# Reordering slot writes, expert choice, norms and two subtractions in the body of a decoder layer

## The diff under test

The eight slot writes of a sequence on GpSimd, issued in one go at step 23, go out in four pairs at steps 7, 15, 23 and 31. The two subtractions that form the low parts of queries and context move from VectorE to GpSimd. The choice of groups moves from behind the weighted values to a place ahead of the second cross rows, and the choice of experts from between the two projection adds to a place right behind those rows. The next tokens' norm on ScalarE moves from step 15 to step 18, its sums behind it, and its transposition ahead of that of the second norm (steps 25 and 26). The token weights move up behind the statistics of the second norm, the second cross output ahead of the split of the normalized tokens, and the shared steps held for the second phase ahead of the cross step that they followed.

```diff
@@ -337,11 +337,12 @@
         AT_QUERY = (-1, -1, -1, 1)
         AT_CONTEXT, AT_THIRD, AT_LOGITS, AT_TANH = 7, (11, 13), (20, 21), 22
         AT_SELF = (17, 18, 19, 21, 22, 24, 25, 27)
-        AT_HALF, AT_ROWS, AT_SLOTS = 17, 29, 23
+        AT_HALF, AT_ROWS = 17, 29
+        AT_SLOTS = (7, 15, 23, 31)
         STEPS = {v: [v] for v in range(26)} | {30: [26], 31: [27]}
         HELD = [[28, 29], [30, 31]]
         LEAD = 5
-        AT_OUT, AT_NORM, AT_FIRST = 20, 25, 28
+        AT_OUT, AT_NORM, AT_FIRST = 20, 26, 25
         XU = 32
         XW = XU // 2
         AU = 8
@@ -541,24 +542,31 @@
                     for t in range(2):
                         op = nc.gpsimd.tensor_tensor(tile(k, t), tile(k, t), bo_s[:], ALU.add)
                     op.then_inc(s["bo_added"], 1)
-                def tokens_to_slots(k):
-                    pool.wait_ge(s["slot_ready"], k - 1)
-                    if k == 2:
-                        pool.wait_ge(s["init_out"], 16)
-                    nc.gpsimd.tensor_copy(sdat[:, :, 0].rearrange("p (t k) -> p t k", t=2),
-                                          token[:, bass.ds(k * 2 - 4, 2)].unsqueeze(2).broadcast_to([P, 2, TOPK])
-                                          ).then_inc(s["sdat_ready"], 1)
-                    hold(pool, s["sdat_ready"], k - 1)
-                    for c in range(2 * TOPK):
+                def tokens_to_slots(k, part):
+                    if part == 0:
+                        pool.wait_ge(s["slot_ready"], k - 1)
+                        if k == 2:
+                            pool.wait_ge(s["init_out"], 16)
+                        nc.gpsimd.tensor_copy(sdat[:, :, 0].rearrange("p (t k) -> p t k", t=2),
+                                              token[:, bass.ds(k * 2 - 4, 2)].unsqueeze(2).broadcast_to([P, 2, TOPK])
+                                              ).then_inc(s["sdat_ready"], 1)
+                        hold(pool, s["sdat_ready"], k - 1)
+                    for c in range(part * 2, part * 2 + 2):
                         nc.gpsimd.indirect_dma_start(
                             slot_table, bass.IndirectOffsetOnAxis(ap=slot_u[:, c:c + 1], axis=0), sdat[:, c, :], None,
                             bounds_check=NE * CAP - 1, oob_is_err=False).then_inc(s["sc_out"], 16)
 
+                if a:
+                    pool.wait_ge(s["q_hi"], k + 1)
+                    nc.gpsimd.tensor_tensor(ql, qf, qh.bitcast(F32), ALU.subtract).then_inc(s["q_split"], 1)
                 for v in range(XU):
+                    if a and v == AT_CONTEXT + 6:
+                        pool.wait_ge(s["c_mid"], k + 1)
+                        nc.gpsimd.tensor_tensor(kp[2], kr, kp[1], ALU.subtract).then_inc(s["c_split"], 1)
                     for i in pieces_ending(k, v):
                         shared_out(i)
-                    if k > 2 and v == AT_SLOTS:
-                        tokens_to_slots(k - 1)
+                    if k > 2 and v in AT_SLOTS:
+                        tokens_to_slots(k - 1, AT_SLOTS.index(v))
                 if n:
                     norm_scale(1, k + 2)
                     norm_shift(1, k + 2)
@@ -569,7 +577,8 @@
                     norm_shift(3, k)
 
                 if k == B + 1:
-                    tokens_to_slots(k)
+                    for part in range(len(AT_SLOTS)):
+                        tokens_to_slots(k, part)
 
             pool.wait_ge(s["sc_out"], B * 2 * TOPK * 16)
             pool.wait_ge(s["xnd_out"], B * 16)
@@ -781,12 +790,12 @@
                 if x:
                     for v in range(LEAD + AU, XU):
                         cross(v)
-                        if n and v == 15:
+                        if n and v == 18:
                             norm_apply(1, k + 1, xn1)
-                        if n and v == 16:
+                        if n and v == 19:
                             token_sums(k + 1, 0)
                             token_sums(k + 1, 1)
-                        if n and v == 18:
+                        if n and v == 20:
                             token_sums(k + 1, 2)
                         if n and v == AT_FIRST:
                             tokens_out()
@@ -976,17 +985,9 @@
                                      cwb[:, GLOB:S].unsqueeze(1).broadcast_to([P, DC, SQ]), ALU.mult
                                      ).then_inc(s["q_scaled"], 1)
 
-                def queries_low():
-                    dve.wait_ge(s["q_hi"], k + 1)
-                    v_.tensor_tensor(ql, qf, qh.bitcast(F32), ALU.subtract).then_inc(s["q_split"], 1)
-
                 def context_rem():
                     dve.wait_ge(s["c_hi"], k + 1)
                     v_.tensor_tensor(kr, va[:, 0:S], kp[0], ALU.subtract).then_inc(s["c_rem"], 1)
-
-                def context_low():
-                    dve.wait_ge(s["c_mid"], k + 1)
-                    v_.tensor_tensor(kp[2], kr, kp[1], ALU.subtract).then_inc(s["c_split"], 1)
 
                 def self_max(u):
 
@@ -1029,25 +1030,24 @@
                         if a:
                             if v == AT_QUERY[3] + 1:
                                 queries()
-                            elif v == AT_QUERY[3] + 3:
-                                queries_low()
                             elif v == AT_CONTEXT + 3:
                                 context_rem()
-                            elif v == AT_CONTEXT + 6:
-                                context_low()
                             if v in AT_SELF:
                                 self_max(AT_SELF.index(v))
                             if v == AT_ROWS:
                                 self_rows()
                         if v == AT_HALF:
                             cross_rows(0)
+                    if a and g:
+                        choice_free()
+                        choose_groups()
                     cross_rows(1)
+                    if a and g:
+                        choose_experts()
                 else:
                     if a:
                         queries()
-                        queries_low()
                         context_rem()
-                        context_low()
                 if a:
                     if not x:
                         dve.wait_ge(s["const_moved"], 1)
@@ -1086,18 +1086,15 @@
                             link(norm_tile(1, k + 1, 1))
                         elif n and q == 2:
                             norm_stats(1)
-                    if g:
-                        choice_free()
-                        choose_groups()
                     dve.wait_ge(s["bo_added"], k + 1)
                     for t in range(2):
                         dve.wait_ge(s["wo_done"], k * 2 + t + 1)
                         link(v_.tensor_tensor(tile(k, t), tile(k, t), qa[:, t * D:t * D + D], ALU.add))
                         op = norm_tile(2, k, t)
-                        if g and t == 0:
-                            choose_experts()
                     link(op)
                     norm_stats(2)
+                    if n:
+                        token_weights(k + 1)
                     norm_apply(2, k, xn2)
 
                 def cross_out(w):
@@ -1118,6 +1115,7 @@
 
                 if x:
                     cross_out(0)
+                    cross_out(1)
                 if a:
 
                     dve.wait_ge(s["n_t"], k + 1)
@@ -1128,10 +1126,6 @@
                     v_.tensor_copy(xp[1], xr).then_inc(s["n_mid"], 1)
                     dve.wait_ge(s["n_mid"], k + 1)
                     v_.tensor_tensor(xp[2], xr, xp[1], ALU.subtract).then_inc(s["n_split"], 1)
-                if x:
-                    cross_out(1)
-                if n:
-                    token_weights(k + 1)
                 if g:
                     take_slots(k)
                 if x:
@@ -1508,11 +1502,11 @@
                     pe.wait_ge(s["xshift1_in"], k * 32)
                     pe.wait_ge(s["vx_ready"], k)
                     for v in range(LEAD):
+                        for n_ in HELD[v] if v < len(HELD) else ():
+                            shared_slot(n_)
                         if v < 2:
                             pe.wait_ge(s["x_max"], k * XU - 1 + v)
                         cross(v)
-                        for n_ in HELD[v] if v < len(HELD) else ():
-                            shared_slot(n_)
                         if v == 1:
                             cross_maxima(1)
                     if not a:
@@ -1559,6 +1553,7 @@
                         if n and v == AT_FIRST:
 
                             pe.wait_ge(s["xn1"], k + 2)
+                            pe.wait_ge(s["ln2_stats"], k + 1)
                             transpose_norm(xn1, qa, "x_t")
                     xweigh(XW - 1)
                 elif a:
```

## The program it belongs to

```python
x = x + attention(layernorm(x))         # 16 heads of 32, 4 key heads, ALiBi, a window mask, queries scaled
                                        # by sigmoid(sum(abs(x)))
x = x + cross_attention(layernorm(x), ctx)   # 32 heads of 16, 8 key heads, 256 context tokens
h = layernorm(x)
sc = sigmoid(h @ gate_w.T) + gate_bias  # 32 experts in 4 groups: best 2 groups, then best 4 experts
y = sum over the 4 chosen experts of weight * (silu(h @ w1[e]) * (h @ w3[e])) @ w2[e]   # at most 128 tokens each
x = x + y + (silu(h @ shared_gate) * (h @ shared_up)) @ shared_down
```

## Where the time went without the edit

| what | value |
|---|---|
| median of 3 runs | 1075.71 us (1073.71 to 1076.17) |
| the profiled execution | 1074.11 us, its span 1072.3 us |
| granted TensorE clock, mean | 0.935 |
| TensorE busy | 920.9 us (86%) |
| VectorE busy | 573.0 us (53%) |
| ScalarE busy | 349.1 us (33%) |
| GpSimd busy | 303.7 us (28%) |
| chain that ended last | TensorE 54%, VectorE 20%, DMA 8%, issue 7%, ScalarE 4%, GpSimd 3% |
| one steady body | 88.29 us, from the transposition of the second norm (L1178) at 257.39 to the same at 345.68 |

### One profiled run, no edit

One profiled execution on the slowest core, in us unless ns is written; L12 is line 12 of the kernel. 1 busy time (PEld: TensorE's weight loads), 2 busy tenths in 40 slices (PEclk: granted clock), 3 DMA queues, 4 the chain that ended last, 5 costly groups with the idle time before them and its releaser, 6 DMA issues.

```text
span 1072.3 us, 16193 instructions
## 1 busy us (share of the span) xinstructions
PE 920.9 (86%) x6123; PEld 561.0 (52%) x6168; DVE 573.0 (53%) x1300; ACT 349.1 (33%) x699; POOL 303.7 (28%) x306
## 2 busy tenths in 40 slices
PE   5476899898989998998898998988899899999990
PEld 4335535654754764674475475445376544444440
DVE  2334855857857774794785776585524222222220
ACT  4020055155236326325523631542610122222210
POOL 4001000120240241124024025015034245555774
PEclk9588589899999998999999999889999999999995
DMA  4902202302300410240240050045061599999742
GB/s 137 317 2 78 61 3 65 95 3 59 100 22 2 125 36 2 75 124 3 59 120 23 6 139 17 2 137 199 1 216 22 157 306 336 341 317 323 170 61 34
DMA packets 101920, 115.14 MB, mean 107 GB/s; under 512 B 12482, under 2 KB 80352, under 8 KB 101840
## 3 DMA queue, kind: packets, MB, share of 16 engines
q1 hardware_dynamic: 83908, 94.42, 28.0%
q0 software_dynamic: 14480, 16.55, 8.0%
q10 hardware_dynamic: 3456, 3.15, 1.0%
HBM read 70.90 MB, written 16.88 MB: 82 GB/s over the span
## 4 chain that ended last, share of the span: by engine, by line
PE 54%; DVE 20%; DMA 8%; issue 7%; ACT 4%; POOL 3%; SPq 2%; another core or an unknown queue 1%; POOLq 0%; DVEq 0%; ACTq 0%
PE qa L1620 5%; DVE mxx L1027 5%; DMA out<-arena,half_ids 4%; PE qa L1285 4%; PE qx L1371 4%; PE pt L1203 4%; PE qa L1203 4%; PE qa L1489 3%; ACT arena L628 3%; PE qx L1427 3%; PE vb L1438 3%; DMA out<-res,half_ids 3%; PE qx L1607 2%; PE qa L1456 2%; SPq L364 2%
## 5 line engine op out<-in xcount | busy, mean ns | idle before, releaser
L628 ACT ACTIVATE arena<-qx 128x512 f32<-128x512 f32 x256 | 148.8, 601 | 160.0 <-PE qx L1427 138.2
L1027 DVE TENSOR_REDUCE mxx<-qx 128x2 f32<-128x512 f32 x256 | 168.5, 685 | 37.7 <-PE qx L1371 35.8
L490 POOL TENSOR_TENSOR rstd<-mv,power 128x2 f32<-128x2 f32 x24 | 16.8, 701 | 449.9 <-DVE mv L855 449.9
L628 ACT ACTIVATE arena<-qa 128x512 f32<-128x512 f32 (+2 forms) x125 | 67.3, 540 | 205.9 <-PE qa L1620 98.5
L1427 PE MATMUL qx<-arena 98*128 98x512 bf16 x256 | 96.7, 400 | 35.0 <-ACT arena L628 25.6
L1371 PE MATMUL qx<-arena 96*128 96x256 bf16 x512 | 104.4, 294 | 16.0 <-DVE mxx L1027 14.5
L1620 PE MATMUL qa<-arena 128*128 128x512 f32 x256 | 115.2, 593 | 1.1 <-ACT arena L628 1.1
L1074 DVE RECIPROCAL rd<-va 128x192 f32<-128x192 f32 x32 | 43.4, 1358 | 96.8 <-PE va L1484 96.8
L1438 PE MATMUL vb<-arena 128*32 128x256 f32 x1024 | 85.1, 405 | 1.5 <-ACT arena L628 0.5
L615 POOL DMA_INDIRECT out<-arena,half_ids x44 | 68.6, 1558 | 54.6 <-DMA out<-arena,half_ids 27.2
L1371 PEld LDWEIGHTS qx<-arena 96*128 96x128 bf16 x512 | 46.4, 102 | 61.8 <-DVE mxx L1027 33.7
(11 more groups left out here) (201 smaller groups left out, 1557.0 us busy)
## 6 DMA issues: line engine op xcount, KB each, us to landing
arena<-in_L_ffn_w SPq DMA_DIRECT2D x96, 512.0 KB
qs<-arena SPq DMA_DIRECT2D x24, 384.0 KB, 5.0
arena<-arena SPq DMA_DIRECT2D x72, 128.0 KB, 2.4
res<-in_x SPq DMA_DIRECT2D x8, 512.0 KB, 8.0
xnd<-arena SPq DMA_DIRECT2D x8, 512.0 KB
ks<-arena SPq DMA_DIRECT2D x48, 64.0 KB, 2.0
arena<-arena SPq DMA_DIRECT2D x48, 64.0 KB, 2.0
arena<-arena ACTq DMA_DIRECT2D x24, 128.0 KB, 3.1
```

Source lines behind the costliest of these rows:

```text
L628: nc.scalar.activation(dst, src, func, **kw).then_inc(s[signal], 1)
L1027: v_.reduce_max(mxx[:, col:col + 3:2], xbank[v % 2].rearrange("p (h n) -> p h n", h=2), AX.X).then_inc(s["x_max"], 1)
```

## Timing with the edit

New time over old: 0.961, so faster.

The kernel after takes 1032.97 us (median of 4 runs, 1031.44 to 1037.29) against 1075.94 us before: a ratio of 0.961, 95% interval 0.959 to 0.964.

The account below looks back on a forecast made before the run. TensorE, 86% busy, was taken to bound the attention bodies. Five steady bodies give 17 us, the first, second and last perhaps 2, new waits take back some 3: 1075.7 - 16 = about 1060 us, 8 in 10 between 1050 and 1071.

Parts of the forecast that it names:

- four pairs of writes: Slot writes on GpSimd, split into pairs: GpSimd is free sooner, but no TensorE wait hangs on them; no gain counted.
- 3.4 us for each steady body: Sum over one steady attention body: 0.85 + 0.9 + 0.8 + 0.45 + 0.4 us, in each of five bodies.
- The four waits of TensorE: TensorE's idle gaps in one body at 307.35, 332.41, 345.68 and 353.41; expected savings 0.85, 0.9, 0.8 and 0.45 us.
- the subtraction for the low queries: Subtraction of 0.95 us at 367.89 leaves VectorE; estimated 1.9 us on GpSimd, delaying low queries by about 1 us.
- The waits for maxima in the first phase: Moving the low queries' subtraction off VectorE spares TensorE perhaps 0.4 us of waits for maxima in each steady body.
- The first, second and last attention bodies: Bodies outside the five steady ones: perhaps 2 us gained together, the slower subtraction being exposed in the first.
- The way to the other side: Split of normalized tokens behind second cross output delays query rows: 3 to 4 us per body, about 1080; slower 0.07.

## Review

### Why the prediction was wrong, and what was right in it

**The main cause of the miss: the slot writes were judged to cost TensorE nothing.** The prediction said that four pairs of writes free GpSimd sooner but that no wait of TensorE hangs on them. With the whole change but the writes in one go again the kernel took 1061.2 us, against 1033.0 with the pairs: 28 us. With the pairs alone, in the otherwise old order, it took 1058.8 us against 1073.9 before: 15 us. So a term that was put at nothing is worth 15 to 28 of the 43 us gained. The forecast of 1060 us is close to the time without the split, but in part by luck: in its trace the new order alone gained 19.2 us up to the fetch of the slot table, and the routed experts behind it, which it doesn't touch, took 4.9 us longer.

**How the burst costs.** GpSimd's eight writes take about 10 us (1.28 us from one to the next) and reached from step 23 over the start of the second phase. There, in five bodies before, ScalarE's fifth exponential waited 2.15 to 3.36 us for TensorE's first weighted values and the scores behind them; the semaphore of the former rose 3.0 to 3.8 us after their row's end. TensorE then idled, and in three of the four steady bodies the granted clock fell to 1.2 GHz behind it: 0.93 to 0.97 in their second phases, 1.00 after. In a later body a ScalarE tanh waited 6.81 us for GpSimd's shared product, which stood behind the burst. Moving the burst showed both ways. With all eight writes behind the shared pieces, at step 31, the second phases took 52 us instead of 44 and TensorE's matmuls broke up: 1085.7 us (one run). With all eight at step 7 the second phases fell to 42.6 us, but in two bodies TensorE waited 7.19 and 6.9 us for a shared product behind the burst: 1058.9 us. A pair occupies GpSimd for about 2.4 us, so little piles up behind it. It isn't free: beside the last pair of a body of the kernel after (387.25 to 389.72) a group of weighted values has a gap of 0.31 us that no semaphore ends and the next group waits 0.77 us, and the second phases took 43.5 to 44.3 us.

**The sign was there to be read.** The trace of before has ScalarE's "remote" wait in each of the five bodies that have both the burst and self attention, and TensorE's wait for ScalarE (2.38 us in the one shown) behind it. The prediction listed gaps that the diff seemed to name, not all gaps of a body.

**The terms that held.** The forecast had 3.4 us for each steady body from the new order, that is, all of the change but the split. With the pairs in place that order took the four steady bodies from 344.1 to 330.5 us: 3.4 us each. The four waits of TensorE that it was to shorten, 1.15, 0.90, 1.12 and 0.47 us, became 0.20 and nothing that the rows show, and the subtraction for the low queries took 1.82 us on GpSimd where 1.9 was estimated. The equality is in part luck: in these four bodies the old waits shrank by 18.0 us, or 4.5 a body, and new ones took about 1 us a body back. The waits for maxima in the first phase, put at 0.4 us a body, shrank by 0.6, but a new wait of 0.36 us for a copy of ScalarE took most of it: 38.9 us per first phase before, 38.8 after.

**Terms that were too small.** The first, second and last attention bodies were given 2 us together. From key projection to key projection the first took 81.2 us before and 81.9 after, the second 86.3 and 81.0; the last gained 0.4 us with the pairs in place: about 5 together, nearly all in the second. The steady body behind these two, which has no slot writes, gained 4.4 us. With the pairs in place the new order was worth 24.2 us up to the fetch of the slot table, where the forecast was 16.

**Why the parts do not add.** By the median times the new order alone gained 12.7 us (1073.9 to 1061.2), the pairs alone 15.1, and both 43. In the traces, one of each, the whole is 10 us more than the sum of the parts. Half of that comes before the fetch of the slot table: there the new order alone gained 19.2 us, the pairs alone 18.6, both 42.8. Of these 5 us, 3.2 lie in the four steady bodies, where the burst, when it is left in, hands part of the new order's gain back: the wait of the fifth exponential grew from 3.30 to 4.44 us in the rows compared. The other half lies in the routed experts, which took 249.1 us before, 254.0 with the new order alone, 251.8 with the pairs alone and 251.5 with both. None of these edits touches them; why they differ is open.

**The way to the other side came, but small.** Query rows that arrive too late were feared to bring 1080 us. In the kernel after TensorE does wait for them, as it did not before: 0.98 us in the second body, 0.21 and 0.44 in two steady ones, 0.24 in the last attention body, not 3 to 4 us in each.

**What stays open** is by which path GpSimd's slot writes hold TensorE. Loading of instructions is not needed for it: no instruction transfer begins between 389.4 and 412.5 us of before, around the wait shown (the one at 389.36 takes 0.88 us). The Trainium skill's page "SBUF — State Buffer", section "SBUF: two separate sides", says that TensorE's access to this memory never waits for another engine. By that the place is not that memory; no run here shows the place, only that TensorE is held.

### What to carry to other kernels

Before costing a change, list every idle stretch of the bounding engine in one steady body and its cause, also those that the change doesn't seem to touch; a wait marked "remote" or "issue" beside a long run of another engine's work is one to try. Break a long run of indirect writes on GpSimd into small parts and look in the trace at what runs beside each part on TensorE and what stands behind it on GpSimd. Where two changes don't add up, compare them stage by stage: here half of what the traces lack lies in a stage that neither touches, and most of the rest where one change handed back what the other gained.

### What the runs showed of the hardware

TensorE was held while GpSimd issued indirect writes that it doesn't depend on: in five bodies of before the semaphore of its first weighted values rose 3.0 to 3.8 us after their row's end, and a group of self weighted values that took 1.3 us in the kernel after (395.75 to 397.06) took from 402.52 to 409.66 beside the burst at step 31. There its weight loads came in pieces with 1.22 to 1.27 us idle between them, while the slot writes came 1.27 to 1.28 us apart. In the bodies looked at, with the burst at step 23 or 31, it began at weighted values, matmuls with 32 output columns; the cross scores and shared steps beside the first writes of the same bursts were not held. With all eight writes at step 7 the semaphore of the gate logits, matmuls of 32 columns near the last write, rose 1.5 to 2.3 us late in three bodies. At step 31 semaphores rose up to 7.5 us late.
